# Output projections of two attention layers: per unit as fp32 products, or per group as three rounded products with features on partitions

## Chip, cores and metric

One Trainium2 chip, all eight cores; each runs the same program on an eighth of the batch, with no traffic between cores. The metric is the device time of the slowest core in microseconds (us), as the median of the runs.

## What is computed

Three attention blocks and a feed-forward block over x (128 sequences of 64 rows, 128 features). A core has 16 sequences, 1024 rows.

```python
# self: ctx = layer_norm(x); cross: ctx of 96 features; both 16 heads of 64
q, k, v = layer_norm(x) @ wq.T, ctx @ wk.T, ctx @ wv.T
attn = softmax(q k^T * SCALE)
x = (attn v, heads joined) @ wo.T + bo + x        # wo: 128 x 1024
# geglu ffn
x = (h * gelu(gate)) @ w_ffout.T + b_ffout + x    # h, gate from layer_norm(x) @ w_geglu.T
# last attention: 8 heads of 128, masked keys, then layer norm of (attn v) @ Wo + x
```

## The kernel before

**Groups, steps, units.** The core's rows are four groups of 256 rows (four sequences, TOK = 256). A step v handles one group in one attention layer: steps 0 to 3 are self attention, 4 to 7 cross attention, 8 to 11 the last one. A step has four quarters s = 0 to 3. Quarters 0 and 1 are its first half and handle unit 2v (two of the group's sequences), quarters 2 and 3 are its second half and handle unit 2v + 1. Units 0 to 15 are called narrow (16 heads). Each engine has its own instruction stream, written by loops over v and s; semaphores tie them. Nothing is scheduled by a tool: the tables at the top (norm_slots, BIAS_AT, SPLITS, first_half, second_half) set the order.

**What a half does, in TensorE's order.** Scores of its unit (L576, into ps_s), two queries of the next step (L243 to L245), the turns of the previous unit (eight transposes of prob, L602), then, in the odd quarter, two more queries with two value products between them, in a second half the transposes of a normed group (head, L505), a projection (project, L667), and the heads of the previous unit (heads_out, L633, into ps_o). From step 6 to 9 a feed-forward group runs along, f = v - 6: its normed rows are turned in the first half (ffn_head), gate products stand at the start of the second half, up products in its odd quarter, the down product (L536) at its end. From step 7 the order inside the quarters differs somewhat (late).

**Rounded products.** Queries, keys, values and gates are matmul3: both operands are split into a rounded high part (fp32r) and the rest, and low x high, high x low, high x high are summed. The high part is copied by ScalarE (high, L767), the rest subtracted by VectorE (low, L873, L881) or, for weights, by GpSimd (L1162). The projection is a plain fp32 product; the trace counts each as two instructions.

**The ring.** Products other than scores and heads go to four banks of PSUM, ps_ring0 to 3, in the order of the table RING. A bank is free when its result is copied out or used; the use four places later waits for that (ring_empty). ScalarE copies queries, values and the first turned half (pt), VectorE the second turned half (pt, L866).

**Softmax of a unit.** VectorE takes the maximum (L1017) and subtracts it (L1024), ScalarE takes exponentials (L797), VectorE sums (L1029, L1031), GpSimd weighs prob with the reciprocal sums (weigh, L1135). The turns of the next half wait for that.

**The projection.** In the even quarter of the half after heads_out, ScalarE copies ps_o to ot (heads_copied, one 128x1024 copy). In the odd quarter TensorE does eight products ot[:, j] x wo[j] of 128x128 for the unit, rows on partitions, and VectorE adds the result to x (residual, L937). So every half of steps 1 to 8 has one projection, of the unit two places back.

**Norms.** norm_stats(m) takes the statistics, GpSimd the root, norm_rows(m) the normed rows (L910), which TensorE turns. For m < 8 the statistics are at quarter 0 of step m - 2 and the rows at quarter 1. For the feed-forward norms m = 8 to 11, the statistics are at quarter 3 of step m - 3, and the rows at the very start of the next step, ahead of VectorE's maximum.

## Time and profile before

| | us |
|---|---|
| median of 3 runs | 238.42 (238.38 to 238.52) |
| the profiled execution | 239.16 |
| its span on the slowest core (core 4) | 237.2 |
| spans of the eight cores | 235.9 to 237.2 |
| TensorE busy | 227.3 |
| VectorE busy | 164.3 |
| ScalarE busy | 145.6 |
| GpSimd busy | 81.4 |

The profile is one execution. Its time of 239.16 is 1.96 above its own span, and 0.74 above the median. The granted clock of TensorE is 0.997 of full speed on this core. A stretch with no idle time of TensorE is one where only its own instructions count; elsewhere the trace names what ended the wait.

### The profile page before, as it was taken

The page shows a single profiled execution, that of the slowest core. Times are in us where ns is not written, and L with a number is a line of the kernel's source. Part 1 is how long each engine was busy: PE and PEld are TensorE (multiplying, and loading weights), DVE is VectorE, ACT ScalarE, POOL GpSimd, SP SyncE. Part 2 cuts the span into 40 slices and gives each one's busy share as a digit, 9 for nine tenths or more (in the row PEclk, how much of TensorE's full clock was granted, in tenths as well). Part 3 has the DMA queues.
Part 4 walks back from the last instruction along what each step waited for, and adds up shares of the span by engine and source line. Part 5 has one row for each costly group of instructions (what it writes and reads, how often), then busy time and mean ns, then how long its engine had stood idle before and what let it go on. Part 6 is the DMA issues. An engine that isn't in the chain of part 4 may idle for free.

```text
span 237.2 us, 8847 instructions; the slowest of 8 cores (235.9 to 237.2 us)
## 1 busy us (share of the span) xinstructions
PE 227.3 (96%) x3872; PEld 209.9 (88%) x3872; DVE 164.3 (69%) x343; ACT 145.6 (61%) x244; POOL 81.4 (34%) x90
## 2 busy tenths in 40 slices
PE   7989999999999999999999999999999999999990
PEld 7868898999999999999999899878999998988880
DVE  2589986986856848556686656675874566878976
ACT  3448696867857858466684687349445816826381
POOL 2018459258246241430503300343225032031342
PEclk9999999999999999999999999999999999999998
DMA  6937434015024000000000000000000000000001
GB/s 130 254 117 158 132 115 70 4 61 165 3 68 115 3 3 0 6 0 3 4 3 3 4 3 0 3 3 3 3 0 3 4 0 3 3 0 25 3 21 49
DMA packets 5768, 9.16 MB, mean 39 GB/s; under 512 B 1473, under 2 KB 3521, under 8 KB 5730
## 3 DMA queue, kind: packets, MB, share of 16 engines
q1 hardware_dynamic: 5730, 8.60, 14.2%
q8 instruction: 31, 0.51, 0.9%
q14 instruction: 7, 0.06, 0.1%
HBM read 8.07 MB, written 0.52 MB: 36 GB/s over the span
## 4 chain that ended last, share of the span: by engine, by line
PE 87%; DVE 5%; DMA 3%; issue 1%; ACT 1%; SPq 1%; POOL 0%; DVEq 0%
PE ps_ring L243 15%; PE ps_ring L244 13%; PE ps_ring L245 13%; PE ps_ring L667 12%; PE ps_o L633 7%; PE ps_ring L602 7%; PE ps_s L576 6%; PE ps_s L591 4%; DMA raw_a<-in_wqk 3%; PE ps_ring L536 3%; PE ps_o L653 3%; PE ps_ring L505 2%; PE ps_ring L512 1%; DVE qk L866 1%; SPq L448 1%
## 5 line engine op out<-in xcount | busy, mean ns | idle before, releaser
L1135 POOL TENSOR_TENSOR prob<-prob,ssum 128x1024 f32<-128x1024 f32 (+1 forms) x24 | 38.8, 1618 | 94.2 <-DVE ssum L1031 94.2
L767 ACT ACTIVATE qk<-ps_ring 128x512 f32<-128x512 f32 (+1 forms) x65 | 38.3, 593 | 12.3 <-PE ps_ring L245 10.8
L1017 DVE TENSOR_REDUCE smax<-ps_s 128x16 f32<-128x1024 f32 (+1 forms) x24 | 25.0, 1043 | 16.6 <-PE ps_s L576 13.3
L767 ACT ACTIVATE ot<-ps_o 128x1024 f32<-128x1024 f32 x16 | 16.4, 1023 | 27.8 <-PE ps_o L633 27.8
L767 ACT ACTIVATE vt<-ps_ring 128x512 f32<-128x512 f32 x48 | 27.8, 595 | 2.9 <-PE ps_ring L245 2.3
L1029 DVE TENSOR_REDUCE ssum<-prob 128x16 f32<-128x1024 f32 (+1 forms) x24 | 24.7, 1030 | 6.3 <-ACT prob L797 6.1
L1024 DVE TENSOR_TENSOR prob<-ps_s,smax 128x1024 f32<-128x1024 f32 (+1 forms) x24 | 25.1, 1044 | 0.7
L797 ACT ACTIVATE prob<-prob 128x1024 f32<-128x1024 f32 (+1 forms) x24 | 22.0, 916 | 5.3 <-DVE prob L1024 5.1
L602 PE MATMUL ps_ring<-ident,prob 128*128 128x128 f32 x160 | 21.5, 273 | 0.0
L243 PE MATMUL ps_ring<-xt_hi,w_self_lo 128*128 128x256 f32 x64 | 19.2, 300 | 0.8 <-ACT qk L767 0.5
L576 PE MATMUL ps_s<-qk 64*64 64x64 f32 x1024 | 18.4, 219 | 0.8 <-DVE qk L866 0.7
L602 PEld LDWEIGHTS ps_ring<-ident,prob 128*128 128x128 f32 x160 | 18.1, 140 | 1.1 <-POOL prob L1135 0.2
L633 PE MATMUL ps_o<-pt,vt 64*64 64x64 f32 x1024 | 18.6, 221 | 0.0
L576 PEld LDWEIGHTS ps_s<-qk 64*64 64x64 f32 x1024 | 16.8, 135 | 1.7 <-DVE qk L866 0.9
L244 PE MATMUL ps_ring<-xt_lo,w_self_hi 128*128 128x256 f32 x64 | 17.9, 279 | 0.4 <-issue 0.4
L633 PEld LDWEIGHTS ps_o<-pt,vt 64*64 64x64 f32 x1024 | 16.4, 134 | 2.0 <-issue 0.2
L767 ACT ACTIVATE xt_hi<-ps_ring 128x256 fp32r<-128x256 f32 x12 | 4.6, 384 | 21.8 <-PE ps_ring L505 15.5
L245 PE MATMUL ps_ring<-xt_hi,w_self_hi 128*128 128x256 f32 x64 | 17.8, 279 | 0.0
L767 ACT ACTIVATE pt<-ps_ring 128x512 f32<-128x512 f32 x24 | 14.4, 599 | 4.2 <-PE ps_ring L602 4.0
L1120 POOL TENSOR_TENSOR varp<-moments,eps 128x2 f32<-128x2 f32 x12 | 2.4, 196 | 39.1 <-DVE moments L900 39.1
L667 PE MATMUL ps_ring<-wo_self,ot 128*128 128x128 f32 x128 | 15.7, 275 | 0.0
L667 PE MATMUL ps_ring<-wo_cross,ot 128*128 128x128 f32 x128 | 15.6, 275 | 0.0
(131 smaller groups left out, 587.0 us busy)
## 6 DMA issues: line engine op xcount, KB each, us to landing
raw_a<-in_wqk SPq DMA_DIRECT2D x3, 256.0 KB, 7.2
raw_a<-in_wv SPq DMA_DIRECT2D x1, 512.0 KB, 10.4
wo_self<-in_wo SPq DMA_DIRECT2D x1, 512.0 KB, 9.9
raw_b<-in_wq SPq DMA_DIRECT2D x1, 512.0 KB, 6.9
wo_cross<-in_wo SPq DMA_DIRECT2D x1, 512.0 KB, 4.5
raw_a<-in_wq SPq DMA_DIRECT2D x1, 512.0 KB, 4.0
raw_b<-in_w_geglu SPq DMA_DIRECT2D x1, 512.0 KB, 5.5
raw_b<-in_wo SPq DMA_DIRECT2D x1, 512.0 KB, 6.4
```

The costliest lines, as they stand in the source:

```text
L243: pe.matmul(out, w_lo, v_hi, start=True, stop=False)
L244: pe.matmul(out, w_hi, v_lo, start=False, stop=False)
L245: return pe.matmul(out, w_hi, v_hi, start=False, stop=True)
L576: mm = pe.matmul(ps_s[64 * c:64 * c + 64, r * HALF + (2 * m + e) * SEQ:r * HALF + (2 * m + e + 1) * SEQ], qk[part, par, 2 * m + c, at:at + ...
L602: last = pe.transpose(ring_bank(use)[:, m * P:(m + 1) * P], prob[:, u % 2, at:at + P], ident[:, :])
L633: mm = pe.matmul(ps_o[64 * r:64 * r + 64, e * HALF + j * SEQ:e * HALF + (j + 1) * SEQ], vt[part, u % 2, h * 64:(h + 1) * 64], pt[part, u % ...
L667: last = pe.matmul(ring_bank(use)[:, 0:D], ot[:, j, :], wo_t[a.name][:, j, :], start=(j == 0), stop=(j == 7))
L767: return act.activation(dst, src, ACT.Copy)
L1017: dve.tensor_reduce(top, ps, AX_X, ALU.max).then_inc(max_done, 1)
L1024: dve.tensor_tensor(p, ps, top.unsqueeze(2).to_broadcast([P, a.heads, SEQ]), ALU.subtract).then_inc(shifted, 1)
L1029: dve.tensor_reduce(total, p, AX_X, ALU.add).then_inc(sum_done, 1)
L1135: pool.tensor_tensor(p, p, ssum[:, u % 2, 0:a.heads].unsqueeze(2).to_broadcast([P, a.heads, SEQ]), ALU.mult).then_inc(prob_ready, 1)
```

## The change

It replaces the projection and moves what hangs on it.

- project runs once a group, at the start of quarter 3 of the next step (projected): 24 products of 128x256 with the weights of wo stationary and ot moving, low x high, high x low, high x high. The result has output features on partitions. ScalarE copies it to projt; later in the same quarter TensorE turns it back with two transposes (turn_back), and VectorE adds 128x256 to x in one instruction (residual).
- ot is a pair ot_hi, ot_lo for a whole group. ScalarE rounds ps_o to ot_hi in two halves (heads_copied), VectorE subtracts to ot_lo in two halves (heads_low). In second halves VectorE does that ahead of its maximum, in first halves behind its copy of the turned tile. heads_out and project wait for ot_low in place of ot_copied.
- wo of both layers is loaded to wo_raw and split in four jobs at (0, 1), (0, 2), (4, 1), (4, 3): high by ScalarE, rest by GpSimd. The cross weights go to the place of the self values' weights; their load now waits for the split of the self ones.
- norm_rows(m) for m = 2 to 7 moves from quarter 1 to quarter 2, so behind the scores' maximum; the bias of these groups moves to quarter 3.
- mask_i has no buffer of its own any more, but lies in orow.

```diff
@@ norm_slots, BIAS_AT
-        return (m - 2, 0), (m - 2, 1)
+        return (m - 2, 0), (m - 2, 1 if m < 2 else 2)
-BIAS_AT = {(0, 0): 0, (0, 1): 1} | {(m - 2, 2): m for m in range(2, END_NORM)}
+BIAS_AT = {(0, 0): 0, (0, 1): 1} | {(m - 2, 3): m for m in range(2, FFN_NORM)} | {(m - 2, 2): m for m in range(FFN_NORM, END_NORM)}
+def projected(v, p):
+    return v - 1 if p == 1 and SELF.first <= v - 1 < LAST.first else None
@@ second_half
-    if narrow(u - 2):
-        uses.append(("proj", u - 2))
+    w = projected(v, p)
+    if w is not None:
+        uses = [("proj", w), *uses, ("back", w)]
@@ SP queue
-            sp.dma_start(wo_t["cross"][:, :, :], chunks("wo2")).then_inc(wo_loaded, 16)
+            sp.wait_ge(split_low, SPLIT_AT[("wo1", 1)] + 1)
+            sp.dma_start(wo_raw[:, :, :], chunks("wo2")).then_inc(wo_loaded, 16)
@@ TensorE
             def project(use):
-                u = use[1]
...
-                pe.wait_ge(ot_copied, u + 1)
+                v = use[1]
+                wo = wo_t[attn(v).name]
...
+                pe.wait_ge(ot_low, 2 * (2 * v + 2))
                 ring_empty(pe, use)
+                ps, count = ring_bank(use)[:, 0:TOK], 0
                 for j in range(8):
-                    last = pe.matmul(ring_bank(use)[:, 0:D], ot[:, j, :], wo_t[a.name][:, j, :], start=(j == 0), stop=(j == 7))
+                    for w, o in ((1, 0), (0, 1), (0, 0)):
+                        last = pe.matmul(ps, wo[w][:, j, :], ot[o][:, j, :], start=(count == 0), stop=(count == 23))
+                        count += 1
+                last.then_inc(ring_done, 1)
+
+            def turn_back(use):
+                ring_read(pe, [("proj", use[1])])
+                ring_empty(pe, use)
+                for k in range(TPG):
+                    last = pe.transpose(ring_bank(use)[:, k * P:(k + 1) * P], projt[:, k * P:(k + 1) * P], ident[:, :])
                 last.then_inc(ring_done, 1)
@@ TensorE, odd quarter: project first, turn_back ahead of heads_out
+                    of = projected(v, p)
+                    if of is not None:
+                        project(("proj", of))
...
-                    if narrow(u - 2):
-                        project(("proj", u - 2))
+                    if of is not None:
+                        turn_back(("back", of))
@@ ScalarE
             def heads_copied(u):
                 act.wait_ge(pv_done, pv_total(u))
-                if u > 0:
-                    ring_filled(act, ("proj", u - 1))
-                copy(ot[:, :, :].rearrange("p j (e q) -> p e j q", e=2),
-                     ps_o[:, :].rearrange("p (e j q) -> p e j q", e=2, j=8)).then_inc(ot_copied, 1)
+                if u % 2 == 0 and u > 0:
+                    ring_filled(act, ("proj", u // 2 - 1))
+                for e in range(2):
+                    o, _, ps = ot_parts(u, e)
+                    copy(o, ps).then_inc(ot_high, 1)
+
+            def projection_out(use):
+                ring_filled(act, use)
+                if use[1] > 0:
+                    ring_filled(act, ("back", use[1] - 1))
+                copy(projt[:, :], ring_bank(use)[:, 0:TOK]).then_inc(ring_release(use), 1)
@@ VectorE
+            def heads_low(u):
+                for e in range(2):
+                    hi, lo, ps = ot_parts(u, e)
+                    dve.wait_ge(ot_high, 2 * u + e + 1)
+                    dve.tensor_tensor(lo, ps, hi, ALU.subtract).then_inc(ot_low, 1)
...
+                        done = 2 * v + s // 2 - 2
+                        if narrow(done) and s == 2:
+                            heads_low(done)
                         if rows_for in FFN_NORMS:
                             norm_rows(rows_for)
...
+                        if narrow(done) and s == 0:
+                            heads_low(done)
```

Two places where the order changes. First TensorE in the second half of step 3, before: from the last value product to the scores of step 4 (xrow is a normed group, L633 the heads of a unit, L576 the scores).

```order
L243 MATMUL ps_ring<-w_self_hi,xt_lo 128x512
L244 MATMUL ps_ring<-w_self_lo,xt_hi 128x512
L245 MATMUL ps_ring<-w_self_hi,xt_hi 128x512
L505 MATMUL ps_ring<-ident,xrow 128x128 x2
L667 MATMUL ps_ring<-wo_self,ot 128x128 x8
L633 MATMUL ps_o<-pt,vt 64x64 x32
L576 MATMUL ps_s<-qk 64x64 x32
```

The same place in the changed kernel, and ahead of it the start of the odd quarter, behind the turns; eight triples of L689 stand there.

```order
L621 MATMUL ps_ring<-ident,prob 128x128 x8
L689 MATMUL ps_ring<-ot_hi,wo_self_lo 128x256
L689 MATMUL ps_ring<-ot_lo,wo_self_hi 128x256
L689 MATMUL ps_ring<-ot_hi,wo_self_hi 128x256
...
L253 MATMUL ps_ring<-w_self_hi,xt_hi 128x512
L524 MATMUL ps_ring<-ident,xrow 128x128 x2
L697 MATMUL ps_ring<-ident,projt 128x128 x2
L652 MATMUL ps_o<-pt,vt 64x64 x32
L595 MATMUL ps_s<-qk 64x64 x32
```

The projection has moved from behind the head's transposes to ahead of the quarter's queries and values; between the head's transposes and the heads of the unit only the turn-back is left, and first halves have no projection.

Second VectorE from the end of step 5 to the end of the first half of step 6, before: the head's scale and subtraction, the residual, the statistics and rows of the first feed-forward norm, and the softmax of unit 12.

```order
L879 TENSOR_SCALAR ps_ring<-ps_ring,raw_a 128x256
L881 TENSOR_TENSOR xt_lo<-ps_ring,xt_hi 128x256
L937 TENSOR_TENSOR x_rows<-ps_ring,x_rows 128x128
...
L910 TENSOR_SCALAR xrow<-x_rows,moments,rstd 128x128 x2
L1017 TENSOR_REDUCE smax<-ps_s 128x16
L1024 TENSOR_TENSOR prob<-ps_s,smax 128x1024
L866 COPY pt<-ps_ring 128x512
L1029 TENSOR_REDUCE ssum<-prob 128x16
L1031 RECIPROCAL ssum<-ssum 128x16
L879 TENSOR_SCALAR ps_ring<-ps_ring,raw_a 128x256
L881 TENSOR_TENSOR fxt_lo<-ps_ring,fxt_hi 128x256
```

And now.

```order
L924 TENSOR_SCALAR ps_ring<-ps_ring,raw_a 128x256
L926 TENSOR_TENSOR xt_lo<-ps_ring,xt_hi 128x256
L988 TENSOR_TENSOR x_rows<-ps_ring,x_rows 128x256
...
L955 TENSOR_SCALAR xrow<-x_rows,moments,rstd 128x128 x2
L1068 TENSOR_REDUCE smax<-ps_s 128x16
L1075 TENSOR_TENSOR prob<-ps_s,smax 128x1024
L911 COPY pt<-ps_ring 128x512
L980 TENSOR_TENSOR ot_lo<-ps_o,ot_hi 128x8x64 x2
L1080 TENSOR_REDUCE ssum<-prob 128x16
L1082 RECIPROCAL ssum<-ssum 128x16
L924 TENSOR_SCALAR ps_ring<-ps_ring,raw_a 128x256
L926 TENSOR_TENSOR fxt_lo<-ps_ring,fxt_hi 128x256
```

Two subtractions of ps_o stand ahead of the sums, the residual is twice as wide, and the order of the rest is the same.

## Rows read from the trace of the kernel before

Core 4, the slowest. Engines: PE TensorE, DVE VectorE, ACT ScalarE, POOL GpSimd. A timeline row is start us, length us, engine, line, operation, out<-in, count, and in brackets the idle time ahead and what ended it.

**Rows 1.** The page, busy time of each engine, its share of the span, instructions.

```profile
PE 227.3 (96%) x3872; PEld 209.9 (88%) x3872; DVE 164.3 (69%) x343; ACT 145.6 (61%) x244; POOL 81.4 (34%) x90
```

**Rows 2.** The page, the chain that ended last, its shares by engine.

```profile
PE 87%; DVE 5%; DMA 3%; issue 1%; ACT 1%; SPq 1%; POOL 0%; DVEq 0%
```

**Rows 3.** Windows: stretch, length, busy time (instructions) per engine, granted clock, DMA.

```profile
127.12:136.88 9.76, 9.76 (x197) 8.98 (x195) 6.23 (x12) 6.10 (x10) 3.48 (x4) 1.00 0.02 4
136.88:150.83 13.95, 13.95 (x227) 13.30 (x221) 7.29 (x15) 10.88 (x16) 2.76 (x3) 1.00 0.01 2
150.83:160.20 9.37, 8.79 (x187) 7.67 (x190) 7.30 (x13) 3.88 (x7) 2.62 (x3) 1.00 0.01 2
...
173.11:181.33 8.22, 8.22 (x144) 7.66 (x146) 5.90 (x13) 3.45 (x7) 3.94 (x4) 1.00 0.01 2
```

**Rows 4.** The chain in order of time, steps 1 to 3: start us, us, what.

```profile
46.41 0.22 PE ps_ring L505 x2
...
61.17 0.87 PE ps_ring L602 x8
...
74.25 1.78 PE ps_ring L667 x16
```

**Rows 5.** Timeline of TensorE: start us, us, engine, line, operation, out<-in.

```profile
59.96 0.28 PE L243 MATMUL ps_ring<-xt_hi,w_self_lo 128*128 128x256 f32 x1
...
60.89 0.28 PE L245 MATMUL ps_ring<-xt_hi,w_self_hi 128*128 128x256 f32 x1
```

**Rows 6.** Groups by line and form: busy us, mean ns of one, idle before.

```profile
L767 ACT ACTIVATE ot<-ps_o 128x1024 f32<-128x1024 f32 x16 | 16.4, 1023 | 27.8 <-PE ps_o L633 27.8
...
L989 DVE TENSOR_TENSOR w_self_lo<-raw_a,w_self_hi 128x512 fp32r<-128x512 f32 x4 | 2.8, 690 | 1.8 <-ACT w_self_hi L767 1.7
```

**Rows 7.** Timeline of VectorE and GpSimd at 23 us.

```profile
22.83 2.15 DVE L910 TENSOR_SCALAR xrow<-x_rows,moments,rstd 128x128 f32<-128x128 f32 x2
22.99 1.91 POOL L1135 TENSOR_TENSOR prob<-prob,ssum 128x1024 f32<-128x1024 f32 x1 [0.30 <-DVE ssum L1031]
```

**Rows 8.** Timeline of GpSimd, the weighing of three units.

```profile
56.61 1.90 POOL L1135 TENSOR_TENSOR prob<-prob,ssum 128x1024 f32<-128x1024 f32 x1
...
147.78 1.90 POOL L1135 TENSOR_TENSOR prob<-prob,ssum 128x1024 f32<-128x1024 f32 x1 [11.07 <-DVE ssum L1031]
...
170.74 1.90 POOL L1135 TENSOR_TENSOR prob<-prob,ssum 128x1024 f32<-128x1024 f32 x1 [8.77 <-DVE ssum L1031]
```

**Rows 9.** Timelines of VectorE, TensorE and ScalarE, step 6, in order of time.

```profile
125.28 0.42 DVE L881 TENSOR_TENSOR xt_lo<-ps_ring,xt_hi 128x256 fp32r<-128x256 f32 x1 [0.45 <-ACT xt_hi L767]
126.06 0.29 DVE L937 TENSOR_TENSOR x_rows<-ps_ring,x_rows 128x128 f32<-128x128 f32 x1 [0.36 <-PE ps_ring L667]
...
128.42 0.60 DVE L910 TENSOR_SCALAR xrow<-x_rows,moments,rstd 128x128 f32<-128x128 f32 x2 [1.19 <-POOL rstd L1122]
...
131.33 0.68 DVE L866 COPY pt<-ps_ring 128x512 f32<-128x512 f32 x1
...
132.06 0.39 PE L243 MATMUL ps_ring<-xt_hi,w_cross_lo 128*128 128x256 f32 x1
...
134.46 0.38 ACT L767 ACTIVATE fxt_hi<-ps_ring 128x256 fp32r<-128x256 f32 x1 [0.98 <-DVE ps_ring L879]
...
139.37 1.57 ACT L784 ACTIVATE gate_t<-ps_ring,raw_a 128x256 f32<-128x256 f32 x4
...
140.69 1.04 PE L602 MATMUL ps_ring<-ident,prob 128*128 128x128 f32 x8
```

**Rows 10.** Timeline of VectorE, two copies of turned tiles, steps 7 and 8.

```profile
154.67 0.68 DVE L866 COPY pt<-ps_ring 128x512 f32<-128x512 f32 x1
...
175.95 0.68 DVE L866 COPY pt<-ps_ring 128x512 f32<-128x512 f32 x1
```

**Rows 11.** The chain in order of time, steps 7 and 8.

```profile
155.40 0.36 PE ps_ring L243
...
176.82 0.22 PE ps_ring L505 x2
```

More of the change, by code:

```diff
@@ L281, in build @@
         pt = sb("pt", [P, 2, 2 * HALF])
-        ot = sb("ot", [P, 8, P])
+        ot = hi_lo("ot", [P, 8, TOK])
+        projt = sb("projt", [P, TOK])
         xrow = sb("xrow", [P, 2, TPG, D])
@@ L410, in split_job @@
                 return (w[:, 4 * c:4 * c + 4, :] for w in (wg_raw, *wg_t))
+            if name in ("wo1", "wo2"):
+                return (w[:, 4 * c:4 * c + 4, :] for w in (wo_raw, *wo_t["self" if name == "wo1" else "cross"]))
             at, rows = PART[name] + 4 * c, P if name == "q" else CD
@@ L432, in head_parts, with ot_parts @@
             return ps, [f[:, use[1] % 2, :] for f in xt]
+        def ot_parts(u, e):
+            at = u % 2 * P + e * SEQ
+            return *(o[:, :, at:at + SEQ] for o in ot), ps_o[:, e * HALF:(e + 1) * HALF].rearrange("p (j q) -> p j q", j=8)
         LAST_FOLDS = [(n, c) for n in ("fold_qk", "fold_last") for c in range(2)]
@@ L627, in heads_out @@
                 if narrow(u):
-                    wait(pe, ot_copied, u)
+                    wait(pe, ot_low, 2 * u)
                     for j in range(8):
@@ L831, in _ @@
                             values_out(act, copy, use)
+                        elif use[0] == "proj":
+                            projection_out(use)
                         elif use[0] == "gate":
@@ L859, in _ @@
                             ring_filled(act, ("query", CROSS.first - 1, 7))
+                        if job == ("wo2", 0):
+                            ring_filled(act, ("value", 2 * CROSS.first - 1, 1))
                         raw, hi, _ = split_job(job)
@@ L893, in norm_stats @@
                 elif m >= NG:
-                    ring_read(dve, [("proj", 2 * (m - NG)), ("proj", 2 * (m - NG) + 1)])
+                    ring_read(dve, [("back", m - NG)])
                 for k in norm_tiles(m):
@@ L1078, in _ @@
                         for use in second_half(v, s):
-                            if use[0] == "proj":
+                            if use[0] == "back":
                                 residual(use)
```

32 lines of the change are left out of this document (17 added, 15 removed).

## The prediction

> **What bounds the kernel now.** First the busy shares: TensorE (PE) is busy for 96% of the span, VectorE (DVE) 69%, ScalarE (ACT) 61%, GpSimd (POOL) 34% [rows 1]. Then the chain that ended last: 87% of it is PE, 5% DVE [rows 2]. So a microsecond of matmul taken from PE is a microsecond of time, as long as nobody makes PE wait. Then the stretches from one scores block to the next, which I call halves: PE is busy all through them, but for 0.6 us in the half from 150.83, and no other engine is over 11 us in a half of 14 [rows 3]. The question is therefore not how much PE gains, but whether DVE and ACT, which get the work, still deliver inside the shorter halves.
>
> **What PE saves.** A unit's projection is sixteen instructions (eight fp32 products of two passes each) in 1.78 us [rows 4]; a group has two, 3.57 us. The new one is 24 products of 128x256. The same form runs in the queries with 0.93 us from the start of one to the start of the eighth after it, 0.116 us each [rows 5]: 24 x 0.116 = 2.79 us. Turning back is two transposes, 0.22 us [rows 4]. 3.57 - 3.01 = 0.56 us a group, eight groups: **-4.5 us**. The bounds are narrow, -4.1 to -4.7 (0.118 and 0.115 a product). All of it lies on the path.
>
> **What moves.** The first half of a step (quarters 0 and 1) loses its projection, 1.78 us; the second gains 3.01 - 1.78 = 1.23 us. That is the heart of the change: first halves of some 9.2 us get 1.8 us shorter while DVE and ACT do more in them.
>
> **What is added elsewhere.** ACT copied a unit's heads in one piece of 1.02 us [rows 6]; now in two halves, which I put at 1.1 us together (half of 1.02 each, and one more start), plus one projt copy per group (0.38 us by a 128x256 copy from PSUM [rows 9]) and four weight splits in steps 0 and 4, 0.6 us each by the size, where its idle time hides them. DVE gets two subtractions of 128x512 per unit at 0.69 us [rows 6]; neighbours on DVE overlap by up to 0.09, so 1.2 to 1.4 us a unit, I take 1.2. In second halves they stand ahead of the maxima and delay these by 1.0 us, which the 1.23 us longer half covers. The projection waits for them: heads end at the half's start, ACT is done 1.2 us later, DVE at 2.1 us, and PE gets there after scores and two queries and turns at 3.4 us: covered by 1.3 us. The bound is that this wait costs up to 0.5 us in each of eight groups if DVE is late; I take nothing. POOL's four new splits (1.3 us) fall beside idle time; the second load of projection weights waits for POOL's second split, and SP has mask and FFN weights behind it, none of which is due for tens of us.
>
> Moving the norm rows behind the scores helps the start: in the first group of steps two row instructions took 2.15 us while POOL's weighing ran beside them [rows 7], and a maximum stood behind them. I count **-0.3** (0 to -0.6) for waits of PE there.
>
> The rows show such a pair of DVE instructions taking 2.15 us beside a POOL instruction. The Trainium skill ("SBUF — State Buffer", section "SBUF: two separate sides") has this as an exclusive lock of the port pair that VectorE and GpSimd share, taken by two-port modes or by two SBUF inputs. If that also held for the new subtractions, each that met a weighing (1.90 us) would wait for its end, and a meeting in one half would add up to 1.9 us to PE's wait there; but their first operand is in PSUM, which by the same rule keeps them out, so the sum with the rule is the sum without it.
>
> **Where PE will wait.** Four places, all in or behind first halves.
>
> *Weighing against turns (steps 1 to 5).* In step 2 POOL's weighing ends at 58.51 [rows 8], the turn that needs it starts at 61.17 [rows 4]: 2.66 us of slack. The half loses 1.78, and two subtractions (1.2) stand ahead of DVE's sums: -0.3 us. Steps 1 and 5 come out within 0.2 of zero by the same count, 3 and 4 stay positive. With hand-over, **+0.7** (0 to 1.5).
>
> *Step 6, first half.* The residual of a projection started at 126.06, when the projection ended, 1.06 before the half began at 127.12 [rows 3, 9]. Now the turn-back ends at that same point, but right behind the head's transposes, and DVE has the head's subtraction first (it ended at 125.70, 1.46 behind the head [rows 9]). The head is now 1.31 ahead of the half, so the residual starts at +0.1 and is 0.13 longer: 1.28 us later. Statistics, root, FFN norm rows (128.42) and maximum follow in a chain; the copy of the turned tile (131.33, ends 132.01) moves too, and PE's fourth query starts right at its end, at 132.06 [rows 9]. So PE waits 1.2 more there and gets 0.2 back behind it: **+1.05**.
>
> *Step 6, second half.* DVE's sums come behind the copy and the two subtractions, 1.28 + 0.67 later, and ACT's fxt_hi, 134.46 [rows 9], with them: at +9.25 of a half that now ends at +9.0. ACT is held by that wait, then has two copies, so it starts the heads 1.5 us behind PE, not 0.15. Its first gate began 2.49 into the half (139.37, four in 1.57) and two gates gave their bank back at 3.28; the turns wanted it at 3.81 (140.69) [rows 9]. The margin was 0.5; now the two banks come 1.35 later: **+1.1**.
>
> *Steps 7 and 8.* In second halves with FFN the projection now stands ahead of everything else, so exponentials or sums come 1.6 us later against the half's end. The weighings ended 1.15 and 0.47 ahead of it (147.78 and 170.74 [rows 3, 8]); POOL's root stands behind them, the FFN rows behind that, and DVE's next maximum is 0.7 and 1.45 us later. The turned tile's copy, 154.67 and 175.95, follows, whose bank PE wants at 155.40 (it waited there already) and at 177.04, right after the transposes [rows 10, 11]. The copies end at 155.35 and 176.63; the first wait grows by 0.7 less 0.2, the second has 0.4 in hand. **+0.5** and **+1.05**. ACT's lateness adds **+0.1**.
>
> **The sum.** -4.5 - 0.3 + 0.7 + 1.05 + 1.1 + 0.5 + 1.05 + 0.1 = -0.3 us. The profiled execution took 239.16 us with a span of 237.2; I put the change on the span, 237.2 to 236.9, and keep the rest, so the median of 238.42 goes to **238.1**. The saving is real and the path gives it back.
>
> **The rivals.** *The cover holds* (25%): the waits of steps 6 to 8 are half of what I count or none, since each hangs on a chain of six hand-overs. For it: in the trace PE waits in only one of those halves. Against: there the margin is visibly zero (131.33 + 0.68 to 132.06). Time: -4.8 + 0.7 + 0 to 2.5, so 234.3 to 236.8, middle 235.9.
>
> *ACT becomes the bound in FFN steps* (22%), the slower side. In second halves of steps 6, 7 and 8 ACT has heads, a table load, four gates, copies, the new projt copy (which holds its queue until the projection is through), another table load and exponentials. From the point where the first gate starts over 3.0 us into the half, every further microsecond is one of PE's, once in each of three halves. I count it at 3.85, 3.35 and 3.05. If ACT falls 0.8 further back in each, it costs 2.4 us: 240.5; its case runs from 239.4 to 242.
>
> *The saving isn't there* (3%): products that read ot and sum 24 deep in one bank could run slower than the queries' ones; at 0.140 us each the eight groups save nothing: 242.6.
>
> **Chances.** My own case, 50%, runs from -1.6 to +1.0 us (236.8 to 239.4). A measurement can tell some 0.2%, 0.48 us. Of my case 43% lies below -0.48, 37% between, 20% above. Faster: 0.25 + 0.21 = 0.46; same 0.19; slower 0.10 + 0.22 + 0.03 = 0.35. The range leaves out the lowest 10% (within the first rival) and the highest 10% (within the second): 234.9 to 240.7.
>
> **What would show it.** PE's busy time down by 4 to 5 us with 192 products and 16 transposes in place of 256 instructions; the product at 0.116; PE idle of about 1 us in each first half of steps 6 and 8, ahead of a query and released by DVE's pt copy; about 1 us ahead of the second turn of step 6 released by ACT's gate; the halves of steps 1 to 3 in pairs of about 7.4 and 10.5 us, of steps 4 and 5 in pairs of 9.2 and 10.6. I am wrong if PE's waits between 127 and 182 us add up to under 2 us, if the projection itself waits for ot_lo, or if the turns of steps 1 to 5 wait over 1.5 us together.

## The result, and the profile after

The changed kernel takes **241.07 us** (240.86, 240.87 and 241.28) against 238.47 us for the kernel before on the same chip: ratio 1.0107, 95% interval 1.0089 to 1.0124. It is slower by 2.6 us, above the predicted range of 234.9 to 240.7. In some runs, here and in the experiments, cores of one die had a granted clock near 0.88; no number below comes from these, and where an experiment had no others, only its halves on cores at full clock are given.

The page of the profiled execution (240.87 us, span 239.1 on core 1): busy time, and the shares of the chain, against [rows 1] and [rows 2].

```profile
PE 225.9 (94%) x3824; PEld 205.3 (86%) x3824; DVE 176.5 (74%) x367; ACT 152.6 (64%) x272; POOL 86.3 (36%) x94
...
PE 69%; DVE 15%; POOL 6%; DMA 3%; ACT 3%; issue 2%; SPq 1%; DVEq 0%; POOLq 0%; ACTq 0%
```

The chain has lost 18 points of PE and gained 10 of DVE, 6 of POOL and 2 of ACT. PE's busy time on core 1 fell by only 1.4 us, because it holds work at half clock (below). On core 4, which kept its clock, it went from 227.27 to 223.56 us, down by 3.7.

The waits of TensorE on core 4, which kept its clock (who waited, for whom, total us, times, longest):

```profile
PE ps_ring L251 <- DVE pt L911: 1.9, 2, 1.3
...
PE ps_ring L251 <- DVE xt_lo L918: 1.3, 2, 0.7
PE ps_ring L251 <- DVE xt_lo L926: 0.9, 2, 0.7
PE ps_ring L621 <- POOL prob L1192: 0.9, 3, 0.4
PE ps_ring L621 <- ACT gate_t L817: 0.8, 2, 0.6
```

The windows of core 4 that answer to [rows 3]: both halves of step 6, the first halves of steps 7 and 8.

```profile
123.81:133.25 9.44, 8.12 (x181) 7.02 (x176) 8.12 (x17) 4.80 (x8) 1.80 (x4) 1.00 0.01 2
133.25:149.71 16.46, 15.73 (x246) 14.53 (x237) 8.97 (x19) 12.64 (x22) 3.79 (x3) 1.00 0.01 2
149.71:157.97 8.26, 7.10 (x160) 5.75 (x163) 7.08 (x12) 3.02 (x5) 1.56 (x4) 1.00 0.01 2
172.54:180.23 7.69, 6.94 (x127) 5.75 (x126) 5.67 (x15) 2.83 (x6) 2.65 (x4) 1.00 0.00 1
```

PE is idle for 1.32, 0.73, 1.16 and 0.75 us there, where before it was idle in one of them for 0.58. In steps 1 to 5 it waits in three second halves, for 0.37 us in 1b and 2b and 0.19 in 5b, each time at the turns and for GpSimd's weighing (0.9 us above). The saving itself is there. In the chain of the same core, the projection and the turn-back of step 1 are:

```profile
40.38 2.81 PE ps_ring L689 x24
...
46.22 0.22 PE ps_ring L697 x2
```

That is 0.117 us a product, 3.03 us a group against 3.57 before.

**The account by halves.** A half runs from one scores block's start to the next in TensorE's timeline; "6a" is the first half of step 6. The column "+ change, no wait" is the half before, less 1.78 in first halves, and in second halves plus 1.23. "Total" runs from the first scores to the start of 9b. Waits that a half had before are still in that column. Best is the kernel of e13_best_start, below.

| | before (core 3) | + change, no wait | changed (core 4) | added wait | predicted | best (core 3) |
|---|---|---|---|---|---|---|
| 0b | 8.04 | 8.04 | 7.69 | -0.35 | -0.3 | 7.70 |
| 1a to 5b | 96.48 | 93.73 | 94.96 | +1.23 | +0.7 | 94.30 |
| 6a | 9.76 | 7.98 | 9.44 | +1.46 | +1.05 | 8.34 |
| 6b | 14.06 | 15.29 | 16.46 | +1.17 | +1.1 | 15.42 |
| 7a | 9.26 | 7.48 | 8.26 | +0.78 | +0.5 | 7.48 |
| 7b | 12.96 | 14.19 | 14.57 | +0.38 | +0.1 | 13.96 |
| 8a | 8.23 | 6.45 | 7.69 | +1.24 | +1.05 | 6.45 |
| 8b | 12.13 | 13.36 | 13.67 | +0.31 | 0 | 13.51 |
| total | 182.85 | | 184.71 | | | 179.12 |

The waits behind 0b add up to 6.57 us where I had 4.5. With the saving (-4.3 to -4.4) and -0.35 they give +1.86, the difference of the totals. One row hangs on the core: 7b before took 12.96 to 13.01 us on cores 1, 3 and 4 and 12.67 to 12.75 on the other five, so the wait added there is 0.38 or up to 0.67 us. Why it has two lengths was not traced.

Part of the rest of the 2.6 us is with core 1, the slowest, whose total is 185.26. Of its surplus of 0.55 us over core 4, 0.37 lies in 6a and 6b (10.17 and 16.10) and 0.24 in steps 1 to 5 (0.20 of it in 3b, not traced); the other halves differ by less than 0.05. Windows of core 1 in 6a and 6b: stretch, length, busy PE, PEld, DVE, ACT, POOL, granted clock.

```profile
131.00:132.00 1.00, 0.77 (x6) 0.77 (x6) 1.00 (x3) 1.00 (x2) 0.00 (x0) 1.00 0.00 0
132.00:133.00 1.00, 1.00 (x5) 0.49 (x4) 1.00 (x2) 0.64 (x2) 0.00 (x0) 1.00 0.00 0
133.00:134.00 1.00, 1.00 (x37) 0.91 (x40) 0.96 (x3) 0.00 (x0) 0.14 (x1) 0.59 0.00 0
134.00:136.00 2.00, 2.00 (x86) 2.00 (x83) 0.58 (x2) 1.81 (x5) 2.00 (x2) 0.50 0.04 8
136.00:137.00 1.00, 1.00 (x31) 0.90 (x26) 0.93 (x2) 0.98 (x3) 0.45 (x1) 0.70 0.00 0
```

TensorE had been idle for 1.3 us in 6a, resumed at 131.2, and ran at 0.50 of its clock (1.2 GHz) from 133.2 to 136.6. From the start of its heads to the start of its scores it needed 1.71 us, where core 4 needed 0.98. Six cores had the same idle time and kept 1.00; cores 1 and 3 did not.

### The profile page after: what moved, and what is told of

Read it like the earlier page. It is cut to its first block, busy times and chain, and to the rows that moved or that the text cites. A ratio compares the mean times of both kernels' runs of the same rounds, so it can differ in the third digit from the quotient of the medians.

```text
span 239.1 us, 8792 instructions; the slowest of 8 cores (237.7 to 239.1 us)
## 1 busy us (share of the span) xinstructions
PE 225.9 (94%) x3824; PEld 205.3 (86%) x3824; DVE 176.5 (74%) x367; ACT 152.6 (64%) x272; POOL 86.3 (36%) x94
## 2 busy tenths in 40 slices
DMA packets 5768, 9.16 MB, mean 38 GB/s; under 512 B 1473, under 2 KB 3521, under 8 KB 5730
## 4 chain that ended last, share of the span: by engine, by line
PE 69%; DVE 15%; POOL 6%; DMA 3%; ACT 3%; issue 2%; SPq 1%; DVEq 0%; POOLq 0%; ACTq 0%
PE ps_ring L251 12%; PE ps_ring L253 10%; PE ps_ring L252 10%; PE ps_ring L689 10%; PE ps_ring L621 6%; PE ps_o L652 5%; PE ps_s L595 5%; DMA raw_a<-in_wqk 3%; POOL prob L1192 3%; PE ps_s L610 3%; PE ps_o L672 3%; PE ps_ring L555 2%; DVE ot_lo L980 2%; DVE smax L1068 2%; DVE ssum L1080 2%
## 5 line engine op out<-in xcount | busy, mean ns | idle before, releaser
L980 DVE TENSOR_TENSOR ot_lo<-ps_o,ot_hi 128x512 fp32r<-128x512 f32 x32 | 20.5, 683 | 4.8 <-ACT ot_hi L800 4.7
L800 ACT ACTIVATE ot_hi<-ps_o 128x512 fp32r<-128x512 f32 x32 | 17.3, 596 | 5.7 <-PE ps_o L652 5.6
L652 PEld LDWEIGHTS ps_o<-pt,vt 64*64 64x64 f32 x1024 | 17.1, 140 | 3.9 <-issue 3.5
L595 PE MATMUL ps_s<-qk 64*64 64x64 f32 x1024 | 18.9, 225 | 0.7 <-DVE qk L911 0.7
L652 PE MATMUL ps_o<-pt,vt 64*64 64x64 f32 x1024 | 19.4, 227 | 0.0
L595 PEld LDWEIGHTS ps_s<-qk 64*64 64x64 f32 x1024 | 17.4, 140 | 1.4 <-DVE qk L911 0.9
L800 ACT ACTIVATE xt_hi<-ps_ring 128x256 fp32r<-128x256 f32 x12 | 4.6, 385 | 21.1 <-PE ps_ring L524 16.2
L911 DVE COPY qk<-ps_ring 96x512 f32<-96x512 f32 (+1 forms) x15 | 10.1, 677 | 8.6 <-PE ps_ring L253 8.6
```

The lines of the kernel that those rows point to most:

```text
L595: mm = pe.matmul(ps_s[64 * c:64 * c + 64, r * HALF + (2 * m + e) * SEQ:r * HALF + (2 * m + e + 1) * SEQ], qk[part, par, 2 * m + c, at:at + ...
L652: mm = pe.matmul(ps_o[64 * r:64 * r + 64, e * HALF + j * SEQ:e * HALF + (j + 1) * SEQ], vt[part, u % 2, h * 64:(h + 1) * 64], pt[part, u % ...
L800: return act.activation(dst, src, ACT.Copy)
L980: dve.tensor_tensor(lo, ps, hi, ALU.subtract).then_inc(ot_low, 1)
```

## Experiments

Halves and totals are counted as above, each on one core. The total of the changed kernel is 184.71, of the kernel before 182.85.

**e1_head.** The self norm's head of step 5 is turned ahead of the last query.

```diff
+    elif (v, p) == (5, 1):
+        uses = q[2:3] + val[0:1] + [("head", v + 2)] + q[3:4] + val[1:2]
```

> The changed kernel with one move: in step 5 the head of step 7 is turned ahead of the last query and the last value product, so that the turn-back stands alone ahead of the heads and VectorE adds the residual at once. Theory A (the first feed-forward norm starts 1.3 us late, because VectorE has the head's subtraction ahead of the residual, and the waits of step 6 hang on it): the residual starts 1 us ahead of the half again, the first half of step 6 shrinks from 9.44 to about 8.3 us and its second half from 16.46 to about 15.3, no core shows a low granted clock there, and the median falls from 241.07 by 2.2 to 3 us, to 238 to 239. Theory B (ScalarE is the bound of the second half with its two table loads): the first half shrinks by 1.1, the second stays at 16.2 to 16.5, median 239.6 to 240.2. Theory C (VectorE's load in the half is what counts, not the late start): both halves within 0.3 us of before the move, median 240.8 to 241.3.

Measured: ratio 1.0037 (1.0024 to 1.0050), total 183.57; these are theory B's halves. 6a fell from 9.44 to 8.34, 6b stayed at 16.43. The late norm is the cause of 1.10 of the 1.46 us in 6a, and has no part in 6b, where the prediction had given it 1.28 of the 1.95 us by which fxt_hi was to be late. No core fell to half clock.

Most of the other 0.36 us in 6a comes from a different part of the change. The bias of the last self norm moved to quarter 3, and GpSimd now reaches it right when VectorE starts the feed-forward norm rows (changed kernel, core 4; e1 has the same):

```profile
126.29 0.72 POOL L1186 TENSOR_TENSOR x_rows<-x_rows,vecs 128x256 f32<-128x256 f32 x1
```

```profile
126.46 0.89 DVE L955 TENSOR_SCALAR xrow<-x_rows,moments,rstd 128x128 f32<-128x128 f32 x2 [1.18 <-POOL rstd L1179]
```

The pair took 0.60 us in the kernel before. It takes 0.60 again, and 6a 9.16 in place of 9.44, in e5_rows_back, where rows and bias are back in their old place. In e11_before_rows, the kernel before with that move alone, the pair takes 0.90 and 6a 10.07 in place of 9.76. So this is 0.28 us of the 1.46.

**e2_stats.** Statistics of m = 2 to 7 one quarter later, out of VectorE's queue ahead of the sums.

```diff
-        return (m - 2, 0), (m - 2, 1 if m < 2 else 2)
+        return (m - 2, 0 if m < 2 else 1), (m - 2, 1 if m < 2 else 2)
```

> The changed kernel with the statistics of the norms m = 2 to 7 moved one quarter later, behind VectorE's sums, where their rows are one half away anyway. Theory A (the turns of steps 1 to 5 wait 1.2 us in all because subtractions and statistics stand ahead of the sums, and the root ahead of GpSimd's weighing): these waits go, steps 1 to 5 get 1.0 to 1.3 us shorter together, median 239.7 to 240.2. Theory B (these waits come from something else, such as the shorter half itself, GpSimd's splits of the cross weights being the last): under 0.4 us gained, and the wait of step 2 stays.

Measured: 240.23 and 240.41 us; total 184.47. Steps 1 to 5 fell by 0.90 (94.06): the waits at the turns are gone, all second halves there are at 10.6, but 1a and 2a rose by 0.2 and 0.6, where TensorE now waits for VectorE's low part of the head. 0b rose from 7.69 to 8.33, so the time missed theory A's.

**e3_proj.** In steps 6 to 8 the projection stands behind the up products.

```diff
-        uses = [("proj", w), *uses, ("back", w)]
+        at = uses.index(("up", f, 1)) + 1 if f is not None else 0
+        uses = [*uses[:at], ("proj", w), *uses[at:], ("back", w)]
```

> The changed kernel with the projection of steps 6, 7 and 8 behind the up products instead of at the start of the odd quarter. Theory A (with the projection first, exponentials, sums and weighing end about 1.6 us later against the end of the half, GpSimd's root and the norm rows behind them): the first halves of steps 7 and 8 go from 8.26 and 7.69 us to about 7.6 and 6.5, together 1.5 to 2 us less, median 239.2 to 239.7. Theory B (the first halves of steps 7 and 8 are long because two subtractions stand ahead of the sums and the second subtraction of the heads): under 0.5 us gained, and the projection behind the up products may even wait for a bank, up to 1 us more per half.

Measured: ratio 1.0042 (1.0026 to 1.0059), total 183.50. 7a fell from 8.26 to 7.48, all of its wait; 8a only from 7.69 to 7.49. So the projection's place is the cause in 7a and not in 8a, where theory A had 6.5.

**e4_all.** The three together.

> The three moves together. Theory A of all three: the gains add, 2.2 to 3 + 1.0 + 1.6, median 235.5 to 236.6, so 0.8 to 1.2% under the kernel before. If one of the other theories holds for one of them, 1 to 2 us more. If the waits share a cause (a late VectorE that catches up in one place and loses it in another), the sum falls short by over 1 us: 237.5 and more.

Measured: ratio 0.9972 (0.9954 to 0.9989), 237.7 to 238.2 us, total 182.06. The three add up as they were measured (1.14, 0.24 and 1.21 us of the total by themselves, 2.65 together); the time expected, 235.5 to 236.6, was missed because each had gained less than theory A gave it. 6b is still 16.43, 7b 14.47, 8b 13.53.

**e7_thin.** The changed kernel, the two ot_lo subtractions one column wide.

```diff
+                    if u in range(2, NARROW_UNITS):
+                        lo, ps, hi = lo[:, :, 0:1], ps[:, :, 0:1], hi[:, :, 0:1]
                     dve.tensor_tensor(lo, ps, hi, ALU.subtract).then_inc(ot_low, 1)
```

> The changed kernel with VectorE's two ot_lo subtractions of every unit from 2 on cut to one column in each of their blocks (128x8 instead of 128x512): the same instructions, order and waits, but about 1.2 us less of VectorE a unit (the low part of the heads is left out of the output projection, apart from those columns). Theory A (these subtractions stand in front of VectorE's sums and of the ffn head, and are the load that the shortened first halves cannot hold): the waits of steps 1 to 5 go to under 0.4 us together (7.4 and 10.2 us for the two halves of steps 1 to 3), the second half of step 6 falls from 16.46 to about 15.3 us and TensorE's wait ahead of its second turn there under 0.2 us; time 236.5 to 238. Theory B (what costs is the place of the projection and of the late norm, not the two subtractions): waits of steps 6 to 8 stay within 0.3 us of the changed kernel's, time 239.8 to 240.8.

Measured: total 182.14, 2.57 less than the changed kernel. Steps 1 to 5 are at 93.83, 0.10 above the column without added waits (1b, ahead of which unit 0's subtractions stay wide, keeps 11.15); 6a is unchanged (9.45), 6b 15.88, 7b 14.00, 8b 13.39. Without the subtractions nearly all of the wait of steps 1 to 5 goes, half of 6b's and about all that was added in 7b and 8b, and nothing in the first halves of 6, 7 and 8. Both theories hold, each in its place.

**e8_thin_firsts.** e4_all, the subtractions thin for units 10, 12 and 14 alone.

> The kernel of e4_all (head, statistics and projection moved), with the two subtractions cut to one column for units 10, 12 and 14 alone, which VectorE does in the first halves of steps 6, 7 and 8. Theory A (in a first half of 8.3 us with the ffn head, VectorE's queue is too long; ScalarE, whose copy of the head stands ahead of its copies of the heads, comes late to the gates by just that): first gate of step 6 from 3.8 us into its half to about 2.7, that half from 16.43 to 15.3 to 15.6 us, the turned tile's copy of step 8 earlier by up to 0.5 us; time lower than e4_all by 1.0 to 1.8 us. Theory B (ScalarE's own added instructions, the two starts for the heads and the projt copy, make it late to the gates): 16.43 falls by under 0.3 us and the time by under 0.5.

Measured: 6b 15.79, 7b 13.91, 8b 13.37; total 180.69. Read with the first gate's start, counted from the start of 6b:

| kernel | first gate at | 6b |
|---|---|---|
| changed | +3.77 | 16.46 |
| e8_thin_firsts | +3.20 | 15.79 |
| e7_thin | +3.19 | 15.88 |
| e13_best_start | +2.30 | 15.42 |

From about +2.7 on, a microsecond of lateness of the gate is one of TensorE's. The trace shows why it is 2.7: the eight turns need two banks, and the second comes back with the fourth gate. That gate ends 1.57 us behind the first one's start, the fifth turn follows 0.14 later in the changed kernel, and without waits it would start at +4.43 (140.69 in [rows 9], four turns more, from scores that start at 136.70): 4.43 less 1.71 is 2.72. Thin subtractions take back 0.58 us of the gates' lateness and leave half a microsecond.

**e10_table, e9_best, e14_table_start, e13_best_start.** In the changed kernel ScalarE's timeline in step 6 (core 4) is

```profile
133.36 0.38 ACT L800 ACTIVATE fxt_hi<-ps_ring 128x256 fp32r<-128x256 f32 x1 [1.55 <-DVE ps_ring L924]
133.64 0.59 ACT L800 ACTIVATE qk<-ps_ring 128x512 f32<-128x512 f32 x1
134.12 0.61 ACT L800 ACTIVATE vt<-ps_ring 128x512 f32<-128x512 f32 x1
134.59 1.11 ACT L800 ACTIVATE ot_hi<-ps_o 128x512 fp32r<-128x512 f32 x2
135.72 1.28 ACT L817 ACT_TABLE_LOAD   x1
137.02 1.57 ACT L817 ACTIVATE gate_t<-ps_ring,raw_a 128x256 f32<-128x256 f32 x4
```

It idles for 1.55 us, and then loads a table for 1.28 us, right ahead of the gates that TensorE's turns will wait for (for 0.62 us, up to 138.00). A one-column Gelu ahead of the idle time moves the load there:

```diff
+                            if use[0] == "ffn_head":
+                                act.wait_ge(const_ready, 2)
+                                act.activation(scrap[:], eps[:, 0:1], ACT.Gelu)
                             high(use)
```

e10 has this edit on the changed kernel, with the wait at the head of ScalarE's stream.

> The changed kernel with edit (2) alone, the one-column Gelu ahead of fxt_hi. Theory A (ScalarE, 1.3 us late through the table load behind a head that waits for VectorE, sets the second half of step 6): 16.46 to about 15.3, step 7 from 14.57 to about 13.9, step 8 from 13.67 to 13.4; first halves unchanged; time 241.1 to about 239.0 (238.5 to 239.5). Theory B (VectorE's queue sets it, ScalarE is only in the chain): 16.46 falls by under 0.4 and the time stays above 240.2.

Measured: 241.38 and 241.46 us, no gain, although theory A's halves came: 6b is 15.41, 7b 13.94, 8b 13.48 and the total 183.23. On cores 1 and 7 the first scores start at 18.2 and 18.6 us, on the others at 15.9 to 16.7; cores 0 and 5 fell to half clock behind 6a, and their 6a and 6b took 26.4 us together, the others' 24.9. The rows of e9_best, whose start is the same, show the first of the two. e9 has e4_all's edits and this one, the statistics of m = 2 back in their old place, and in quarters with gates VectorE's sums right behind the products.

> e4_all with three more edits. (1) The statistics of m = 2 alone go back to quarter 0 of step 0: in e4_all its rows met GpSimd's weighing and took 2.47 us in place of 0.60, and the second half of step 0 was 8.34 us against 7.69; expected 7.7, so -0.6. (2) ScalarE runs a one-column Gelu ahead of its copy fxt_hi, in the 1.4 to 1.55 us in which it waits for VectorE there anyway, so that the 1.28 us table load no longer stands between its copies of the heads and the first gate. If ScalarE's lateness is what delays the second turn, the second half of step 6 goes from 16.43 to 15.2 to 15.4, step 7 from 14.47 to about 13.7, step 8 from 13.53 to about 13.35: -1.8 to -2.2. If it is VectorE's late ot_lo or maximum instead, 16.43 stays within 0.3. (3) In quarters with a feed-forward group VectorE takes the sums right behind the products, not behind the last query's copy: in step 7 that copy waited 2.49 us for TensorE with the exponentials done, so the weighing, the root and the ffn rows come up to 1.3 us earlier and the 1.0 us of waits in the first half of step 8 go: -0.2 there, since that half is 7.49 against 7.4 elsewhere, at most -0.5. Together 2.6 to 3.3 us under e4_all: 234.5 to 235.2. The opposing case (the table trick moves the wait to VectorE's low part of the head) gives 236.3 to 237.

Measured: 237.47 us (one run), above all that was expected; core 0 has a total of 179.01, first scores at 15.86, but on core 1 they start at 18.52. ScalarE's first row and windows of TensorE on core 1:

```profile
6.20 1.28 ACT L810 ACT_TABLE_LOAD   x1 [6.20 <-DMA raw_a<-in_wqk]
```

```profile
8.00:10.00 2.00, 0.00 (x0) 0.00 (x0) 1.40 (x3) 0.78 (x3) 0.00 (x0) 1.00 0.88 274
10.00:12.00 2.00, 1.76 (x13) 1.76 (x14) 1.91 (x4) 1.84 (x4) 0.00 (x0) 0.89 1.08 345
12.00:14.00 2.00, 2.00 (x11) 2.00 (x11) 1.47 (x7) 0.57 (x1) 0.33 (x2) 0.50 0.60 225
```

The wait had pushed the program's first table load, at 0.73 us before, behind the weights' arrival; TensorE idled through 8 to 10 us. On cores 1 and 4 it had been idle for 2.8 us and fell to half clock; on the other six, idle for 0.4 to 1.1 us, it did not. (In e12_best_again, the same kernel, cores 1 and 4 began at 16.2 us and cores 0, 5, 6 and 7 at 18.3 to 20.1.) With the wait at the Gelu:

> The changed kernel with only the one-column Gelu ahead of fxt_hi, with the wait placed as in e13_best_start. From e10_table's halves (second half of step 6 16.46 to 15.41, step 7 14.57 to 13.94, step 8 13.67 to 13.48) less 1.9 us than the changed kernel: 239.0 to 239.8 us, ratio 1.001 to 1.006, with cores whose TensorE falls to 0.50 after its idle in the first half of step 6 near the top. Rival (the start was not the cause): 241.2 to 241.6 as in e10_table.

Measured: ratio 1.0063 (1.0037 to 1.0090), where the changed kernel has 1.0107, and 240.3 to 241.1 us against 239.0 to 239.8 expected: the table load's place is worth about 1 us of the median. The halves 6b to 8b are 15.41, 13.93 and 13.48, together 1.9 us less. Cores 1 and 7 again fell to half clock behind the idle time in 6a, which this edit leaves alone; on core 1 6a and 6b took 10.43 and 15.92 against 9.45 and 15.41. And steps 1 to 5 rose from 94.96 to 95.38, some 0.1 us in each second half. From start to start, the longer first one included, the projection's products are 0.123 us apart in all four kernels with the new one-column tile scrap (e9, e10, e13, e14), and 0.121 in those without it; whether the tile's place in SBUF is the reason, no run separates.

> e9_best with ScalarE's wait for the constants moved from the start of its stream to each one-column Gelu. In e9_best that wait at the start had pushed the first table load from 0.73 us to behind the first weights' arrival at 5 to 6.5 us; the load's 1.28 us went into the start on every core, and on two of eight cores (18.5 us in place of 15.9 for the first scores) TensorE, idle through 8 to 10 us, then ran at 0.50 of its clock for some 3 us. If this is right, the first table load is back at 0.7 to 0.8 us, all first scores at 15.3 to 16.5 us, the halves stay as in e9_best, and the time is 233.9 to 235.2 us, ratio 0.981 to 0.987. If the late cores are a matter of the run, some first scores stay at 18.5 and the time at 236.5 to 237.5.

Measured: **235.49 us, ratio 0.9844 (0.9820 to 0.9869)**, all first scores at 15.5 to 16.2 us, the table load back at 0.73. The halves are those of e9_best, and it is faster than both kernels. ScalarE and the shares of the chain (core 3):

```profile
130.84 1.28 ACT L889 ACT_TABLE_LOAD   x1
132.14 0.20 ACT L889 ACTIVATE scrap<-eps 128x1 f32<-128x1 f32 x1
132.38 0.38 ACT L810 ACTIVATE fxt_hi<-ps_ring 128x256 fp32r<-128x256 f32 x1
...
134.57 1.61 ACT L827 ACTIVATE gate_t<-ps_ring,raw_a 128x256 f32<-128x256 f32 x4
```

```profile
PE 79%; DVE 10%; DMA 3%; ACT 3%; issue 2%; SPq 1%; POOL 0%; DVEq 0%
```

8a is 6.45, which is the half without any wait, from 7.49 in e4_all. The three edits of e9_best came together, but with the Gelu alone 8a stays at 7.70 (e14), and the statistics of m = 2 lie in step 0; so the 1.04 us go with the place of the sums. In the changed kernel VectorE and GpSimd stood like this at the end of step 7 (core 4):

```profile
169.58 0.68 DVE L911 COPY qk<-ps_ring 96x512 f32<-96x512 f32 x1
170.17 1.20 DVE L1080 TENSOR_REDUCE ssum<-prob 128x16 f32<-128x1024 f32 x1
...
174.78 0.60 DVE L955 TENSOR_SCALAR xrow<-x_rows,moments,rstd 128x128 f32<-128x128 f32 x2 [1.71 <-POOL rstd L1179]
...
175.90 0.41 DVE L918 TENSOR_TENSOR xt_lo<-ps_ring,xt_hi 128x256 fp32r<-128x256 f32 x1
```

```profile
171.81 1.90 POOL L1192 TENSOR_TENSOR prob<-prob,ssum 128x1024 f32<-128x1024 f32 x1 [9.53 <-DVE ssum L1082]
173.67 0.20 POOL L1177 TENSOR_TENSOR varp<-moments,eps 128x2 f32<-128x2 f32 x1
173.94 0.70 POOL L1179 TENSOR_TENSOR rstd<-varp,mhalf 128x2 f32<-128x2 f32 x1
```

The sums wait behind a copy of TensorE's last query, the weighing behind the sums, the root behind the weighing, the rows behind the root, and behind the rows and the maximum VectorE's low part (L918), whose end lets TensorE go on at 176.37 after a wait of 0.74 us. The last run below shows the same chain from its middle: e15_weigh_thin, which cuts the weighing short, has 7a at 7.48 and 8a at 6.86, where e5_rows_back, its parent, has 8.26 and 7.69.

**e5_rows_back, e11_before_rows, e6_before_lows, e15_weigh_thin: the norm rows.** e5 undoes one part of the change, e11 is that part alone on the kernel before.

```diff
-        return (m - 2, 0), (m - 2, 1 if m < 2 else 2)
+        return (m - 2, 0), (m - 2, 1)
```

> The changed kernel with one part undone: the norm rows (and with them the bias) of m = 2 to 7 back at quarter 1, ahead of the sums of the same half, as in the kernel before. If the move earned what the prediction gives it at the start (0.3 us, from row instructions beside POOL's weighing): the second half of step 0 goes from 7.69 to about 8.0 us, and steps 1 to 5 wait more, as the rows then stand in the short first halves ahead of the sums: time 241.2 to 242.5. Rival (rows in the second half now stand in the way of the next head): steps 1 to 5 get shorter by 0.5 us or more, time under 240.6.

> The kernel before with the one part alone: the norm rows of m = 2 to 7 behind the scores of quarter 2, the bias at quarter 3. The prediction's term: 0.3 us faster, all of it at the start (the second half of step 0 from 8.04 to about 7.8). Theory A (in the kernel before six pairs of row instructions met GpSimd and took 1.5 to 2.3 us in place of 0.6, but the halves were long enough to hide all but the first): time 238.0 to 238.4, steps 1 to 5 within 0.2 us together. Rival (they were already costing): the second halves of steps 1 and 2 (9.69 and 9.33) fall by 0.3 or more each, time under 237.7.

> The kernel before (fp32 products for each unit, all halves as long as they were) with VectorE's two 128x512 subtractions added for every narrow unit, at the places where the changed kernel has them; their result is not used, but the projection, the next heads and ScalarE's next copy wait for them. Theory A (the load costs only where first halves are 1.8 us shorter): the halves of steps 1 to 5 stay within 0.1 us, step 6 waits under 0.5 us; time 238.4 to 239.3. Rival (1.2 us more of VectorE a unit costs by itself, whatever the length of a half): time 239.8 to 241, with waits in steps 1 to 6 as in the changed kernel.

Measured: e11 has ratio 1.0023 (1.0009 to 1.0036): 0b falls to 7.68, but 2a rises from 9.12 to 10.01 (TensorE waits there for VectorE's low part of the head) and 6a to 10.07; alone, the move is worth nothing. e5 has totals of 191.59 and 192.08 on cores 0 and 1, **6.9 us above the changed kernel**, nearly all in steps 1 to 5 (101.29), far above what either case of its expectation gave. e6, the kernel before with the two subtractions, has a total of 191.71, 8.9 above the kernel before: neither of my theories' numbers (the load was to cost under 1, or 1.5 to 2.5). Its pairs of row instructions in steps 1 to 5 lasted 3.50, 3.26, 2.45, 1.80 and 2.07 us, 5.7 us more in all than in the kernel before, with the subtractions and the maximum behind them. So e6 doesn't price the subtractions by themselves; e7 does. VectorE and GpSimd in e5, core 0:

```profile
36.24 1.19 DVE L1080 TENSOR_REDUCE ssum<-prob 128x16 f32<-128x1024 f32 x1
37.46 0.25 DVE L1082 RECIPROCAL ssum<-ssum 128x16 f32<-128x16 f32 x1
37.63 4.44 DVE L955 TENSOR_SCALAR xrow<-x_rows,moments,rstd 128x128 f32<-128x128 f32 x2
```

```profile
37.35 1.28 POOL L1219 TENSOR_TENSOR ct_lo<-kt,ct_hi 96x512 fp32r<-96x512 f32 x1
38.58 1.91 POOL L1192 TENSOR_TENSOR prob<-prob,ssum 128x1024 f32<-128x1024 f32 x1
40.45 1.28 POOL L1219 TENSOR_TENSOR w_cross_lo<-raw_b,w_cross_hi 128x512 fp32r<-128x512 f32 x1
```

The pair of rows, 0.60 us elsewhere, lasts until GpSimd's third instruction has ended. In steps 2 to 5 it takes 4.20 and three times 2.15 us. e15 cuts GpSimd's weighing in e5.

> e5_rows_back (norm rows ahead of the next half again), with GpSimd's weighing of units 2 to 15 cut to the first key column of each head (the other columns of prob stay unweighted: that part of the softmax is left out). In e5_rows_back VectorE's pair of row instructions took 2.15 us in steps 3 to 5 and 4.44 us in step 1, always ending with GpSimd's last instruction of that stretch. Theory (the pair cannot run while GpSimd is in a tensor operation, so it lasts as long as GpSimd does): 0.6 to 0.9 us in steps 3 to 5, and in step 1 about 2.6 to 2.9 us, since two weight splits of 1.28 us each remain there. Rival (the rows are slow in that place for a reason of their own, their operands or the transfers): still 2.15 us in steps 3 to 5.

Measured (core 3): the pair takes 0.55 us in steps 3 to 5 and, with the two splits left,

```profile
38.11 2.78 DVE L955 TENSOR_SCALAR xrow<-x_rows,moments,rstd 128x128 f32<-128x128 f32 x2
```

and steps 1 to 5 are at 94.83 in place of 101.29. The rows do not run beside a tensor operation of GpSimd; the place as such costs nothing in steps 1 to 5. This agrees with the Trainium skill ("SBUF — State Buffer", section "SBUF: two separate sides"), which has the port pair shared by the two engines as an exclusive lock, that a VectorE instruction takes in a two-port mode or with two inputs in SBUF. The subtractions read one of their two operands from PSUM, and they stayed out of it. The tile ot_lo in the changed kernel, core 1 (shortest, median and longest in ns, first and last start), and who waited for it:

```profile
L980 DVE TENSOR_TENSOR ot_lo<-ps_o,ot_hi x32: 676/680/693, 33.7 to 183.1; 128x512 fp32r<-128x512 f32 x32
...
  PEld ps_ring L689: 0.2, 1
```

None of the 32 subtractions was lengthened by GpSimd, though 13 of them ran beside one of its tensor operations. The same meeting explains 0b in e2 and e4, where the pair of m = 2 took 2.47 us beside the weighing.

## Why the prediction was wrong, point by point

- **What bounds the kernel, and what PE saves**: right. 0.117 us a product, 0.22 for the turn-back, -4.3 where I had -4.5 with bounds of -4.1 to -4.7; TensorE's busy time fell by 3.7 us on core 4, where I had 4 to 5. The projection waited once, for 0.2 us.
- **Norm rows at the start, -0.3**: 0b gave -0.35. But the step priced the move only at the start and against the kernel before. In the changed kernel, whose rows would stand behind more of VectorE's work and beside four more weight splits of GpSimd, it is worth 6.9 us: the part without which the rest could not be made.
- **Steps 1 to 5, +0.7** (0 to 1.5): 1.23, inside its bounds, at the turns and for GpSimd's weighing as forecast. e7 shows the two subtractions ahead of the sums as the cause; with the statistics out of the same queue (e2) these waits went too.
- **6a, +1.05**: 1.46. The mechanism was right for 1.10 (e1). Another 0.28 comes from the bias that the change moved to GpSimd's queue beside the feed-forward rows (e5, e11); the step had nothing for that. The last 0.08 was not traced.
- **6b, +1.1**: 1.17, and that this is so near is in part luck. The step added the late norm (1.28) and the subtractions (0.67). But TensorE's wait in 6a delays the half as well as VectorE, so the norm's lateness does not count in 6b (e1). The gates came 1.10 us later, not 1.35. And by the numbers in the step, 1.35 less a margin of 0.5, the wait is 0.85 and not 1.1: that margin is the first bank's, while the second bank decides, and it leaves next to none. Moving the table load takes away 1.05 of the 1.17 and shortening the subtractions 0.58; the two overlap, since lateness counts only from +2.7 on.
- **The gates' place** (3.85, 3.35, 3.05, deciding from 3.0): [rows 3] takes the start of the scores from the chain, which has it up to 0.18 us later than the timeline. In the timeline's count the 3.85 and 3.0 of 6b are 4.03 and 3.18. Measured were 3.77, 3.28 and 2.91, and the point at which they decide is 2.7.
- **7a, +0.5, and 8a, +1.05**: 0.78 and 1.24. The projection's place is the cause in 7a; in 8a it is 0.20, and the sums behind the last query's copy 1.04. The step also had the wrong wait growing: the one for the turned tile's copy in 7a stayed as it was (0.54 us, before 0.55), and the new ones, of 0.59 in 7a and 0.74 in 8a, are for VectorE's low part, which stands behind the late maximum.
- **ACT's lateness, +0.1**: 0.38 (up to 0.67 by the other cores' 7b) and 0.31 in 7b and 8b, from the same point at 2.7 us. The prediction's own count, 3.35 and 3.05 against 3.0, gives 0.4; the sum took 0.1.
- **Not in the prediction at all**: TensorE's clock behind the new idle time. It is 0.37 us on core 1, out of the 0.7 us between the totals' 1.86 and the measured 2.6; of the others 0.24 lie in core 1's steps 1 to 5, and the rest is open.

So the failed step is the waits of TensorE in the sum: 4.5 us where 6.57 were measured. Each term is short, by 0.53 (steps 1 to 5), 0.41 (6a), 0.07 (6b), 0.28 (7a), 0.28 and 0.31 (7b and 8b) and 0.19 us (8a), and always to the same side. In three places the term left out something that was late as well: the bias in 6a, the sums behind a query's copy in 8a, the second bank of the turns in 6b to 8b. These 2.07 us, 0.2 of the saving and the 0.7 beside the totals make up the 3.0 us between 238.1 and 241.07.

The time lies in the range of the rival in which ScalarE becomes the bound (239.4 to 242), but that rival did not come: it wants the gates 0.8 us later than counted, and they came earlier. The waits added in 6b, 7b and 8b, 1.86 us in all, go when ScalarE's table load is moved (e14), and in 6b and 7b they end with its gates; yet 1.43 of them also go when only VectorE's subtractions are cut (e7). Most of the rest comes from VectorE.

## What to carry to other kernels

Work that is moved from the bounding engine into shorter stretches of the others pays only if each queue is then put in a new order: here the same products with five edits of place went from 1.1% slower to 1.6% faster than the kernel before. When a chain of hand-overs gets late, list what else in the same stretch is late too, and which of several banks or buffers comes back last, before the term is written down. Look for an engine that idles ahead of a fixed cost, as ScalarE did for 1.55 us ahead of a 1.28 us table load, and for VectorE's SBUF instructions beside GpSimd's.

## What the runs showed of the hardware

- A pair of 128x128 tensor_scalar instructions with both ends in SBUF took 0.55 to 0.60 us alone, 0.89 beside a bias addition of GpSimd, 2.15 beside a weighing, and 4.44 beside three GpSimd instructions in a row, each time to just behind the end of the last.
- An idle time of TensorE of 1.3 us in 6a was followed by 3.4 us at 1.2 GHz on two of eight cores of the changed kernel, while six with the same idle time kept 2.4 GHz. With the same idle time it was one core of eight in e2, three in e3 and two in e10. In the changed kernel a wait behind it hid most of the loss (6a and 6b together 26.3 against 25.9 us); with the gates early it showed (26.35 against 24.86 in e14).
- A wait written ahead of ScalarE's first instruction delayed its first table load from 0.73 to between 4.1 and 6.5 us (e9, e10, e12).
